# A ternary feed-forward stage: output tiles in pairs in a bank of their own, tokens turned two tiles at a time, ScalarE's rounding one turn later

**Trace summary.** The page is one execution under the profiler, slowest core; times in us unless marked ns, Lnnn a source line. Parts: engine busy times, 40 slices in busy tenths (PEclk is TensorE's granted clock), DMA queues, the critical chain, the costliest instruction groups (busy, mean ns, idle before and its releaser), DMA issues. The chain is left out here.

```text
span 2445.2 us, 35299 instructions
## 1 busy us (share of the span) xinstructions
PE 2011.6 (82%) x12539; PEld 1503.4 (61%) x12554; DVE 1720.5 (70%) x2939; ACT 1175.1 (48%) x2292; POOL 622.1 (25%) x816
## 2 busy tenths in 40 slices
PE   4799935555489859995949999999782999999999
PEld 2599924334355538994725545554362888888888
DVE  5577769877767777866868788887265666666665
ACT  2455516555475415533615777777583222222222
POOL 3555510000254313543523444444110000000000
PEclk9899968667899979998967999999796999999999
DMA  3000010000000020002783445552143000000000
GB/s 127 18 1 1 1 54 0 1 0 1 26 3 22 23 78 27 18 1 87 245 189 52 82 79 88 92 96 46 58 151 138 27 18 27 26 27 27 27 9 10
DMA packets 100255, 122.34 MB, mean 50 GB/s; under 512 B 11505, under 2 KB 78833, under 8 KB 99569
## 3 DMA queue, kind: packets, MB, share of 16 engines
q1 hardware_dynamic: 98224, 116.60, 19.4%
q10 hardware_dynamic: 1856, 3.48, 0.4%
HBM read 73.51 MB, written 46.40 MB: 49 GB/s over the span
## 5 line engine op out<-in xcount | busy, mean ns | idle before, releaser
L2359 ACT ACTIVATE attention_weights<-attention_psum_b 128x512 f32<-128x512 f32 (+3 forms) x768 | 324.5, 494 | 157.0 <-PE attention_psum_b L2274 152.9
L2324 DVE TENSOR_REDUCE attention_negmax<-attention_psum_a 128x2 f32<-128x1024 f32 (+3 forms) x384 | 349.8, 953 | 71.0 <-PE attention_psum_a L2254 37.6
L2844 ACT ACTIVATE moe_hf<-moe_psum_hidden 128x512 f32<-128x512 f32 x176 | 105.3, 598 | 329.8 <-PE moe_psum_hidden L114 329.8
L2274 PE MATMUL attention_psum_b<-attention_qT,attention_kT 64*128 64x512 f32 (+3 forms) x768 | 219.5, 421 | 7.5 <-ACT attention_weights L2359 5.8
L2248 PE MATMUL attention_psum_a<-attention_kT,attention_qT 64*128 64x512 f32 (+3 forms) x768 | 179.2, 426 | 34.9 <-DMA attention_mask_halves<-attention_mask_a 22.9
L2274 PEld LDWEIGHTS attention_psum_b<-attention_qT,attention_kT 64*128 64x128 f32 x768 | 116.6, 190 | 109.4 <-ACT attention_weights L2359 98.1
L2289 PE MATMUL attention_psum_pv<-attention_weights,attention_v_in 128*32 128x512 f32 (+3 forms) x1536 | 165.0, 510 | 0.2
L2248 PEld LDWEIGHTS attention_psum_a<-attention_kT,attention_qT 64*128 64x128 f32 x768 | 90.9, 196 | 98.4 <-DVE attention_negmax L2324 59.9
L2208 POOL TENSOR_SCALAR_AFFINE_SELECT attention_weights<-attention_weights 128x512 f32<-128x512 f32 x128 | 81.2, 634 | 139.3 <-ACT attention_weights L2359 137.5
L2188 POOL TENSOR_SCALAR_AFFINE_SELECT attention_qT<-attention_negmax_turned 8x1024 fp32r<-8x1024 f32 x64 | 69.5, 1086 | 147.9 <-DVE attention_negmax_turned L2338 144.8
L1112 PE MATMUL bitnet_psum_bank<-bitnet_xh,W1Q 128*128 128x512 f32 x128 | 56.3, 530 | 54.3 <-DVE bitnet_cv L1304 53.4
(11 more groups left out here) (440 smaller groups left out, 6160.2 us busy)
## 6 DMA issues: line engine op xcount, KB each, us to landing
heads_turned<-qkv_parts SPq DMA_DIRECT2D x32, 512.0 KB, 4.4
attention_kT<-heads_turned SPq DMA_DIRECT2D x96, 128.0 KB, 4.7
attention_qT<-heads_turned SPq DMA_DIRECT2D x96, 128.0 KB, 7.4
values<-qkv_values SPq DMA_DIRECT2D x32, 256.0 KB, 2.8
attention_v_in<-values SPq DMA_DIRECT2D x16, 512.0 KB, 7.4
xf_turned<-after_xs SPq DMA_DIRECT2D x32, 256.0 KB, 2.0
moe_xs<-xf_turned SPq DMA_DIRECT2D x8, 1024.0 KB, 6.3
X<-in_x SPq DMA_DIRECT2D x4, 1024.0 KB, 13.3
```

What stands on the lines that cost most here:

```text
L2274: pe.matmul(ring_b[y % 3][:, 0:cols.stop - cols.start], kT[q, k, h // 2, j * P:(j + 1) * P], qT[q, k, h // 2, cols], start=True, stop=True ...
L2324: v.tensor_reduce(nm[:, f, i, 2 * p:2 * p + 2], ring_a[g % 2][:, :, 0:n_cols], AX.X, ALU.max, negate=True)\
L2359: act.activation(pt[:, x % PT, h, lo:HALF], ring_b[y % 3][:, 0:HALF - lo], ACT.Exp).then_inc(b_read.sem, 1)
L2844: act.activation(hf[:, j % 2], hid[u % RING][:], ACT.Gelu).then_inc(act_read.sem, 1)
```

**Old kernel.**

| what | value |
|---|---|
| three runs | 2446.46 us median (2444.34 to 2447.53) |
| the profiled execution | 2446.93 us, span 2445.2 us |
| granted TensorE clock, whole span | 0.911 of full |
| the stage, 360 to 646 us: VectorE busy | 234.50 of 286 us |
| ... ScalarE busy | 152.93 us |
| ... TensorE busy, granted clock | 153.84 us, 0.73 |
| ... output add, 128x256 (L1344) | 32 of 483 ns |
| ... statistics of it (L1349) | 32 of 415 ns |
| ... `low`, 128x256 (L1293) | 32 of 420 ns |
| ... `scale_hidden`, 128x1024 (L1330) | 32 of 1220 ns |
| ... `conv`, 128x1023 (L1301, L1304) | 32 of 1277 and 32 of 1283 ns |

**Reference program.**

```python
def act_quant(x):
    scale = 127.0 / jnp.clip(jnp.max(jnp.abs(x), axis=-1, keepdims=True), 1e-05)
    return jnp.clip(jnp.round(x * scale), -128, 127) / scale
def weight_quant(w):
    scale = 1.0 / jnp.clip(jnp.mean(jnp.abs(w)), 1e-05)
    return jnp.clip(jnp.round(w * scale), -1, 1) / scale
def bit_linear(x, w):
    return jnp.einsum('bsd,hd->bsh', act_quant(x), weight_quant(w))     # values of the forward pass
h = bit_linear(x, w1)                     # 256 -> 1024
h = depthwise_conv1d(h.transpose(0, 2, 1), conv_w, conv_b).transpose(0, 2, 1)
h = jax.nn.silu(h)
return bit_linear(h, w2)                  # 1024 -> 256
...
x = x + jnp.tanh(g_ffn[0]) * _L0_ffn_ref(_layernorm(x, axis=-1), ...)
```

**Modification.** It does five things. The outputs leave the two `bank`s and get a PSUM tile `pout` of one bank that holds two output tiles; they are made, waited for and added in pairs. The two `tq` tiles become one of twice the width, so that two tiles of tokens are turned, rounded and subtracted by one instruction each on ScalarE and VectorE; for the first batch every second pair goes through `wide`. Chunk 2 comes ahead of the outputs on TensorE, and the first pair ahead of the turning of the maxima. ScalarE's `round_odd` takes, in each step of the loop, the chunk that VectorE scaled one step earlier; the last one follows the loop. On VectorE the pairs stand before and after `scales`, behind `quantise`, and behind `larger(t, 1)`.

```diff
-        tq = [ps(f"tq{i}", [P, KC, P]) for i in range(2)]
+        tq = ps("tq", [P, KC, 2 * P])
         wide = ps("wide", [P, SEQ])
         bank = [ps(f"bank{i}", [P, SEQ]) for i in range(2)]
+        pout = ps("out", [P, 2, DIM])
+        def turned(b, j):
+            return wide[:, 0:512].rearrange("p (c t) -> p c t", c=KC) if b == 0 and j % 2 else tq[:]
...
             @block.tensor
-                def turn_tokens(b, i):
-                    n = b * BT + i
-                    pe.wait_ge(xd_ready, n + 1)
+                def turn_tokens(b, j):
+                    n = b * BT // 2 + j
+                    pe.wait_ge(xd_ready, 2 * n + 2)
                     if n >= 2:
-                        pe.wait_ge(xl_ready, n - 1)
-                    for c in range(KC):
-                        m = pe.transpose(tq[n % 2][:, c, :], xn[:, i, c * P:(c + 1) * P], G["EYE"][:])
+                        pe.wait_ge(xl_ready, n if b else n - 1)
+                    for i in range(2):
+                        for c in range(KC):
+                            m = pe.transpose(turned(b, j)[:, c, i * P:(i + 1) * P], xn[:, 2 * j + i, c * P:(c + 1) * P], G["EYE"][:])
                     m.then_inc(tokens_turned, 1)
...
-                def output(b, i):
-                    u = use_of["output", b, i]
-                    if i == 0:
+                def outputs(b, j):
+                    n = b * BT // 2 + j
+                    if j == 0:
                         pe.wait_ge(q2_even_ready, (b + 1) * HC // 2)
                         pe.wait_ge(q2_odd_ready, (b + 1) * HC // 2)
-                    pe.wait_ge(bank_used, u - 1)
-                    for m8 in range(HC):
-                        m = pe.matmul(bank[u % 2][:, 0:DIM], q2[:, m8, i * P:(i + 1) * P],
-                                      W["W2Q"][:, m8 * DIM:(m8 + 1) * DIM], start=m8 == 0, stop=m8 == HC - 1)
-                    m.then_inc(bank_made, 1)
+                    if n:
+                        pe.wait_ge(out_read, 2 * n)
+                    for i in range(2):
+                        for m8 in range(HC):
+                            m = pe.matmul(pout[:, i, :], q2[:, m8, (2 * j + i) * P:(2 * j + i + 1) * P],
+                                          W["W2Q"][:, m8 * DIM:(m8 + 1) * DIM], start=m8 == 0, stop=m8 == HC - 1)
+                    m.then_inc(out_made, 1)
...
                     if new:
                         chunk(t, 1)
+                        chunk(t, 2)
+                    if outs:
+                        outputs(t - 2, 0)
                     if old:
                         turn_max(t - 1)
                     if outs:
-                        for i in range(3):
-                            output(t - 2, i)
-                    if new:
-                        chunk(t, 2)
-                    if outs:
-                        output(t - 2, 3)
+                        outputs(t - 2, 1)
                     if old:
                         spread_scale(t - 1)
                     if outs:
-                        for i in range(4, BT):
-                            output(t - 2, i)
+                        outputs(t - 2, 2)
                     if new:
                         chunk(t, 3)
+                    if outs:
+                        outputs(t - 2, 3)
                     for m8 in range(4, HC):
                         if coming:
-                            turn_tokens(t + 1, 2 * m8 - 8)
-                            turn_tokens(t + 1, 2 * m8 - 7)
+                            turn_tokens(t + 1, m8 - 4)
                         if new:
                             chunk(t, m8)
...
             @block.scalar
                     for m8 in range(4, HC):
                         if coming:
-                            high(t + 1, 2 * m8 - 8)
-                            high(t + 1, 2 * m8 - 7)
+                            high(t + 1, m8 - 4)
                         if new:
                             silu(t, m8 - 2)
                             tap1(t, m8)
-                        if old:
-                            round_odd(t - 1, 2 * m8 - 7)
+                        if old and m8 > 4:
+                            round_odd(t - 1, 2 * m8 - 9)
                     if new:
                         silu(t, HC - 2)
+                    if old:
+                        round_odd(t - 1, HC - 1)
...
             @block.vector
-                def outputs(b, first, last):
+                def add_outputs(b, j):
                     v.wait_ge(r2_steps, b * 5 + 5)
...
+                    v.wait_ge(out_made, b * BT // 2 + j + 1)
+                    for i in range(2 * j, 2 * j + 2):
+                        n = b * BT + i
+                        v.scalar_tensor_tensor(G["X"][:, n, :], pout[:, i % 2, :], s2[:, b % 2, i:i + 1], G["X"][:, n, :],
+                                               ALU.mult, ALU.add).then_inc(out_read, 1)
+                    for i in range(2 * j, 2 * j + 2):
+                        n = b * BT + i
+                        v.wait_ge(out_read, n + 1)
+                        v.bn_stats(G["STAT"][:, n, :], G["X"][:, n, :]).then_inc(out_used, 1)
...
                     if outs:
-                        outputs(t - 2, 0, 3)
+                        add_outputs(t - 2, 0)
                     if old:
                         scales(t - 1)
+                    if outs:
+                        add_outputs(t - 2, 1)
                     if coming:
                         quantise(t + 1)
+                    if outs:
+                        add_outputs(t - 2, 2)
                     if new:
                         conv(t, 2)
                         larger(t, 1)
                     if outs:
-                        outputs(t - 2, 3, BT)
+                        add_outputs(t - 2, 3)
                     for m8 in range(4, HC):
                         if coming:
-                            low(t + 1, 2 * m8 - 8)
-                            low(t + 1, 2 * m8 - 7)
+                            low(t + 1, m8 - 4)
```

More of the change, by code:

```diff
@@ L1040, in bitnet_stage @@
     QUANT = 5 + 2 * BT
-    uses = [("chunk", 0, 0)]
-    for t in range(BATCH + 2):
-        new, outs = t < BATCH, t >= 2
-        if new:
-            uses.append(("chunk", t, 1))
-        if outs:
[L1049 to L1058, removed]
     with stage(nc, "bitnet") as (sb, ps, sem):
@@ L1071, in bitnet_stage @@
         taps, bias = sb("taps", [P, HC, 3]), sb("bias", [P, HC])
-        tq = [ps(f"tq{i}", [P, KC, P]) for i in range(2)]
+        tq = ps("tq", [P, KC, 2 * P])
         wide = ps("wide", [P, SEQ])
         bank = [ps(f"bank{i}", [P, SEQ]) for i in range(2)]
+        pout = ps("out", [P, 2, DIM])
+        def turned(b, j):
+            return wide[:, 0:512].rearrange("p (c t) -> p c t", c=KC) if b == 0 and j % 2 else tq[:]
         names = ("quant_steps", "xd_ready", "tokens_turned", "xh_ready", "xl_ready", "wide_made", "bank_made", "bank_used",
-                 "tap1_ready", "conv_steps", "silu_ready", "size_ready", "max_done", "r2_steps", "r2b_ready", "scaled", "magic_ready", "rounded", "q2_even_ready", "q2_odd_ready", "out_used")
+                 "tap1_ready", "conv_steps", "silu_ready", "size_ready", "max_done", "r2_steps", "r2b_ready", "scaled", "magic_ready", "rounded", "q2_even_ready", "q2_odd_ready", "out_made", "out_read", "out_used")
         (quant_steps, xd_ready, tokens_turned, xh_ready, xl_ready, wide_made, bank_made, bank_used,
-         tap1_ready, conv_steps, silu_ready, size_ready, max_done, r2_steps, r2b_ready, scaled, magic_ready, rounded, q2_even_ready, q2_odd_ready, out_used) = (sem(w) for w in names)
+         tap1_ready, conv_steps, silu_ready, size_ready, max_done, r2_steps, r2b_ready, scaled, magic_ready, rounded, q2_even_ready, q2_odd_ready, out_made, out_read, out_used) = (sem(w) for w in names)
         taps_in, coming_in = sem("taps_loaded"), sem("cross_weights_loaded")
@@ L1091, in _ @@
             def _(pe):
-                def turn_tokens(b, i):
-                    n = b * BT + i
-                    pe.wait_ge(xd_ready, n + 1)
+                def turn_tokens(b, j):
+                    n = b * BT // 2 + j
+                    pe.wait_ge(xd_ready, 2 * n + 2)
                     if n >= 2:
-                        pe.wait_ge(xl_ready, n - 1)
-                    for c in range(KC):
-                        m = pe.transpose(tq[n % 2][:, c, :], xn[:, i, c * P:(c + 1) * P], G["EYE"][:])
+                        pe.wait_ge(xl_ready, n if b else n - 1)
+                    for i in range(2):
+                        for c in range(KC):
+                            m = pe.transpose(turned(b, j)[:, c, i * P:(i + 1) * P], xn[:, 2 * j + i, c * P:(c + 1) * P], G["EYE"][:])
                     m.then_inc(tokens_turned, 1)
                 def chunk(t, m8):
-                    u = use_of["chunk", t, m8]
+                    u = t * HC + m8
                     if m8 == 0:
-                        pe.wait_ge(xl_ready, t * BT + BT)
```

(60 more changed lines are left out.)

**Effect.** The edit saved 1.1% of the run time.

| | before | after |
|---|---|---|
| runs of one comparison, median (lowest to highest) | 2446.99 us (2444.34 to 2451.45) | 2419.59 us (2416.32 to 2422.86) |
| ratio, 95% interval | | 0.9886 (0.9866 to 0.9906) |
| span of the profiled execution | 2445.2 us | 2421.1 us |
| the changed stage in it | 293.56 us | 267.54 us |

The kernel became 27 us faster, 12 us more than forecast and beyond the range. The stage alone lost 26.0 us. Its length is read from VectorE's timeline, from its first instruction in the stage to the first of the next stage's statistics.

The account below looks back on a forecast made before the run. VectorE was taken to bound the stage, busy 234.5 of 286 us. Terms of -22 (rounding), -2 (merged tokens, fewer handovers) and +10 (single output bank) summed to -14 us, giving 2432 us, range 2425 to 2441.

Parts of the forecast that it names:

- The rounding, forecast at 22 us: In the stage's turns, ScalarE rounding chunks scaled one turn earlier removes VectorE's waits on xh and sizes: 14.5 + 7.5 us.
- That ScalarE's work per step fits inside VectorE's: Per turn, ScalarE's work of about 6.2 us fits in VectorE's 7.3 us, so the waits should go.
- The rival: Rounding delay moves to last size and q2 hand-over, saving 8 us; unoverlapped pairs cost 18: 2456 us; slower given 0.04.
- The pairs of tokens, forecast at 2 us: Merged 512-column `high` and `low`, with fewer handovers at the start, should give 2 us more.
- The output pairs, forecast to cost 10 us: With a single output bank TensorE waits until both tiles of a pair are read; four unoverlapped pairs per turn cost 10 us.
- losses of 1, 3.5, 1.5 and 4 us in turns 2 to 5: Cost of unoverlapped output pairs: 1 us in turn 2, 3.5 in turn 3, 1.5 in turn 4, 4 in the last.
- took the old outputs as overlapped: Before the change, TensorE was said to fill one output buffer while VectorE read the other; no separate size given.
- priced a pair at up to 3.2 us: Output matmuls at 0.14 to 0.20 us each make a pair 2.2 to 3.2 us, then about 1 us of adding.

**Why the forecast had the right direction and too small a gain.**

The main cause of the measured 27 us is the order of ScalarE's work. With the odd chunks rounded one step later, and nothing else changed, the stage fell from 293.56 to 271.25 us, and with that one part taken out of the changed kernel it rose from 267.54 to 290.34 us: 22 to 23 us of the 26.0 that the stage lost. Put in one after another, the later rounding, the pairs of tokens and the output pairs took the stage from 293.56 to 271.25, 271.33 and 267.54 us. The forecast had gains of 22 and 2 us and a loss of 10, so nearly all that it missed lies in the last part.

- **The rounding, forecast at 22 us: right in mechanism but for one wait.** The argument was that in each step of the loop (the forecast says turn) ScalarE waits for VectorE's scaling, rounds for 2.3 us, and only then takes the high part that VectorE's next step wants, seven times. With the rounding moved and nothing else, six of the seven waits of about 2.05 us on it went, and the waits on sizes of 1.3 us with them, all but one: the loops of turns 1, 2 and 3 became 7.9, 7.8 and 5.4 us shorter. The seventh wait, at the head of turn 2, stayed at 2.22 us, and it did not come back when the rounding alone was put back in the changed kernel. There ScalarE stood behind a chunk that TensorE made after the last four outputs; that wait belongs to the outputs. So the mechanism gives 21.1 us in the loops, and that this kernel's stage fell by 22.3 us, so near the forecast, is in part luck: the head of turn 2 became 1.9 us shorter and turn 5 1.3 us longer, where the same output matmuls ran at other clocks. That ScalarE's work per step fits inside VectorE's showed as steps of 7.1 us on VectorE with no idle time between them, from 9.3 before. The rival, that the delay would turn up again at the last size or at the hand-over of q2, did not happen: the last size is waited for 1.08 us, from 0.81, and TensorE stands 14.53 us before the last turn in both.
- **The pairs of tokens, forecast at 2 us: none in sum.** With the outputs as before and the later rounding in both, the stage took 271.33 us with pairs of tokens and 271.25 us without. They saved 1.05 us at the start, as the forecast argued; 1.2 us more in the head of turn 2 went with a lower clock on the output matmuls there, and whether the pairs of tokens caused that is open.
- **The output pairs, forecast to cost 10 us: this is the step that failed.** With the outputs alone put back in the two shared banks and their old places the stage was 3.8 us longer, so this part is a gain of 3.8 us. The forecast had losses of 1, 3.5, 1.5 and 4 us in turns 2 to 5. Measured were gains of 5.2, 1.2 and 3.8 us and a loss of 4.5, and a loss of 2.0 us in turn 1, where chunk 2 now stands ahead of the maxima, which the forecast left out.

Two things were wrong in that step. It took the old outputs as overlapped (TensorE filling one buffer while VectorE reads the other), although the 19.6 us that VectorE waited for them stood in the profile that it started from, 14.6 of them in turns 2 to 4; after the change 9.6 us are left there. In the kernel before, in turn 2, four of the eight tiles waited for a chunk's bank, TensorE idle for 5.57 us, until VectorE had quantised and convolved, which also held up chunk 3 and so ScalarE's high part; in turn 4 the first tile came 3.84 us late, behind the turning of the maxima. And it priced a pair at up to 3.2 us, by dividing a stretch of 24 matmuls that ran at a mean granted clock of 0.57; in the changed kernel ten of the twelve pairs of turns 2 to 4 took 1.9 us.

What the pairs need is their places. In their own bank but in the old order the stage took 280.13 us: 12.6 us more than with the new order and 8.8 more than with the outputs one at a time in the shared banks. The first pair ahead of the maxima is worth 5.7 us in turn 4, where TensorE otherwise stands for 12.70 us until the last maximum comes, and 0.6 and 1.9 us in turns 2 and 3. The rest there was not taken apart: an estimated 4.3 us goes with a lower clock on three pairs, and what is left with the pairs beside quantising in turn 2 and with chunks 2 and 3 not held up by the pairs.

In the last turn the loss has the mechanism of the forecast: TensorE stands 1.04 us after each pair until VectorE has read it. With every second pair in an idle chunk bank the turn took 13.81 us instead of 18.61: 3.6 us of this are the three hand-overs, the rest nearly the second pair's higher clock. The Trainium skill, "PSUM — Partial Sum Buffer", section "PSUM bank collisions raise a hardware error", says that two engines may not use one bank on the same partitions at once and that the hardware does not hold one back. No run here shows a collision; the pairs that run on without a stop are those in different banks.

**What to carry to other kernels.**

On an engine that works in order, look for an instruction that waits for another engine's result of the same step and stands ahead of what that engine wants next: taking the result of the step before, where buffers allow it, was worth 22 us of 294 here. But ask of each such wait what that engine stood behind: one of seven here stood behind the outputs and not behind the rounding. Before charging a change for lost overlap, ask whether the old code had that overlap: the waits listed for the old code are time that the new one may win back, and a long run of matmuls divided by its count mixes the clock's two levels and is no price of one. A buffer of its own pays by the places that it allows; move the work into another engine's idle time, and where a single buffer leaves both engines taking turns, borrow an idle one.

**What the runs showed of the hardware.**

The granted TensorE clock differed between kernels in a turn with the same instructions. The last turn begins after 15 us without a matmul. In the changed kernel the first pair ran at 0.50 (1.2 GHz), the second at 0.53 and the third at 1.00 (2.4 GHz); with the maxima turned first, three pairs ran at 0.50. Columns are the stretch, its length, busy time of five engines, then the clock:

```profile
603.40:606.90 3.50, 3.50 (x16) 2.16 (x16) 0.00 (x0) 0.00 (x0) 0.00 (x0) 0.50 0.00 0
608.10:611.40 3.30, 3.30 (x16) 2.10 (x16) 0.51 (x2) 0.00 (x0) 0.00 (x0) 0.53 0.00 0
612.60:614.40 1.80, 1.80 (x16) 1.40 (x16) 0.52 (x2) 0.00 (x0) 0.00 (x0) 1.00 0.00 0
```

```profile
620.00:623.50 3.50, 3.50 (x16) 2.19 (x16) 0.55 (x2) 0.00 (x0) 0.00 (x0) 0.50 0.00 0
```

A pair takes 3.6 us at the one level and 1.92 at the other. The turn took 16.65, 18.61 and 20.40 us in three kernels whose last turn is the same, with one, two and three pairs at the lower clock or close to it (the one took 3.2 us at a mean of 0.58); a difference of up to 3.8 us in such a turn can be the clock's and says nothing of an edit elsewhere.
